# Issuing the inverse w transforms of two chunks together in a Fourier layer kernel

### What does this kernel compute?

```python
def spectral_conv(x, w1, w2):                       # x: b, c=32, h=64, w=64
    x_ft = jnp.fft.rfft2(x)
    out_ft = zeros(...)
    out_ft[:, :, :M1, :M2]  = einsum('bixy,ioxy->boxy', x_ft[:, :, :M1, :M2], w1)    # M1 = M2 = 12
    out_ft[:, :, -M1:, :M2] = einsum('bixy,ioxy->boxy', x_ft[:, :, -M1:, :M2], w2)
    return jnp.fft.irfft2(out_ft, s=(h, w))

h = layer_norm(x @ fc0_w + fc0_b, ln0_g, ln0_b)
for i in range(4):
    x1 = spectral_conv(h, w1r[i] + 1j * w1i[i], w2r[i] + 1j * w2i[i])
    x2 = einsum('bchw,oc->bohw', h, conv_w[i]) + conv_b[i]
    h = layer_norm(x1 + x2, ln_g[i], ln_b[i])       # over the 32 channels
    if i < 3:
        h = gelu(h)
h = gelu(h @ fc1_w + fc1_b); h = gelu(h @ fc2_w + fc2_b); h = (h @ fc3_w + fc3_b)[..., 0]
```

### What was edited?

The first parities of chunks 0 and 1 are both issued ahead of chunk 0's convolution. An even chunk then has only its convolution. At each odd chunk four halves are issued in a row: the second parity of the even chunk, the first parity of the chunk two ahead of that one, the second parity of the odd chunk, and the first parity of the chunk two ahead of it. The waits inside `half` are as before, and so are all other engines.

```diff
                     else:
                         if c == 0:
                             half(0, 0)
+                            half(1, 0)
                         for i in range(4):
                             mm = pe.matmul(bank[:, 128 * i:128 * i + 128], h[:, (u * S + 4 * c + i) * 128:(u * S + 4 * c + i) * 128 + 128],
                                            convw[:, layer, :] if l is None else convw[:, bass.ds(layer, 1), :], start=False, stop=False,
                                            skip_group_check=True)
-                        half(c, 1)
-                        if c + 1 < NCH:
-                            half(c + 1, 0)
+                        if c % 2:
+                            for k in (c - 1, c):
+                                half(k, 1)
+                                if k + 2 < NCH:
+                                    half(k + 2, 0)
                 if LAG <= c < NCH + LAG:
                     d = c - LAG
                     pe.wait_ge(main_free, m + d + 1)
```

### Where does the old version spend its time?

One profiled execution on the slowest core, in us unless ns is written; L12 is line 12 of the kernel. 1 busy time (PEld: TensorE's weight loads), 2 busy tenths in 40 slices (PEclk: granted clock), 3 DMA queues, 4 the chain that ended last, 5 costly groups with the idle time before them and its releaser, 6 DMA issues. The chain is left out here.

```text
span 980.5 us, 22808 instructions; the slowest of 8 cores (972.4 to 980.5 us)
## 1 busy us (share of the span) xinstructions
PE 837.5 (85%) x9527; PEld 574.0 (59%) x9527; DVE 512.9 (52%) x1120; ACT 493.4 (50%) x763; POOL 276.4 (28%) x203
## 2 busy tenths in 40 slices
PE   5798999899999899999899999997999962945546
PEld 3485777677777677777777877674222211533334
DVE  5665556856556856656856657564010012555435
ACT  0753746555645544745654754445888850421101
POOL 1701005735305634404743404434000005000010
PEclk9999999999999999999999999997999995967558
DMA  5004006004006004006004006100000000000000
GB/s 164 1 2 98 2 3 194 2 3 98 2 2 195 2 3 98 2 3 163 33 3 98 2 3 185 58 1 1 1 1 5 1 5 23 1 0 1 0 1 5
DMA packets 30261, 35.88 MB, mean 37 GB/s; under 512 B 27280, under 2 KB 27536, under 8 KB 28240
## 3 DMA queue, kind: packets, MB, share of 16 engines
q1 hardware_dynamic: 29708, 33.97, 13.0%
q0 software_dynamic: 384, 0.39, 0.2%
q10 hardware_dynamic: 68, 0.07, 0.0%
HBM read 24.59 MB, written 9.83 MB: 35 GB/s over the span
## 5 line engine op out<-in xcount | busy, mean ns | idle before, releaser
L871 ACT ACTIVATE h<-tp,consts 128x512 f32<-128x512 f32 x160 | 138.1, 870 | 76.8 <-PE tp L462 75.7
L896 POOL TENSOR_TENSOR rstd<-var,mhalf 128x16 f32<-128x16 f32 x48 | 139.8, 2913 | 6.3
L831 DVE TENSOR_REDUCE ssum<-sq 128x16 f32<-128x512 f32 x128 | 86.5, 681 | 57.0 <-ACT sq L860 56.5
L462 PE MATMUL tp<-consts,xn 128*128 128x128 f32 x640 | 105.0, 288 | 8.7 <-DVE xn L801 3.5
L449 PE MATMUL main<-convw,h 128*128 128x128 f32 x768 | 105.7, 281 | 0.0
L462 PEld LDWEIGHTS tp<-consts,xn 128*128 128x128 f32 x640 | 69.5, 142 | 61.7 <-issue 41.3
L860 ACT ACTIVATE sq<-main 128x512 f32<-128x512 f32 x96 | 57.3, 597 | 92.7 <-PE main L433 80.9
L449 PEld LDWEIGHTS main<-convw,h 128*128 128x128 f32 x768 | 94.1, 193 | 10.9 <-issue 10.9
L720 POOL TENSOR_SCALAR t_w<-t_w 128x1152 f32<-128x1152 f32 x8 | 25.0, 3127 | 247.0 <-DVE t_w L651 247.0
L433 PE MATMUL main<-zq,consts 64*128 64x256 f32 x384 | 87.5, 431 | 3.1 <-DVE xn L822 2.4
L399 PE MATMUL aux<-consts,yd 96*32 96x128 f32 x2048 | 70.0, 278 | 12.8 <-DVE zq L651 6.1
(11 more groups left out here) (266 smaller groups left out, 1510.2 us busy)
## 6 DMA issues: line engine op xcount, KB each, us to landing
mixw<-in_tok_mix SPq DMA_DIRECT2D x4, 2304.0 KB, 14.4
y_scratch<-t_w SPq DMA_DIRECT2D x64, 144.0 KB, 3.2
yd<-y_scratch SPq DMA_DIRECT2D x8, 1152.0 KB, 8.4
mixw<-in_block_consts SPq DMA_DIRECT2D x1, 3441.5 KB, 16.5
yd<-in_x SPq DMA_DIRECT2D x2, 384.0 KB, 7.4
consts<-in_tok_consts SPq DMA_DIRECT2D x1, 488.5 KB, 5.5
xs<-in_tok_raw SPq DMA_DIRECT2D x1, 368.5 KB, 3.5
gat<-tok,rows POOLq DMA_INDIRECT x12, 2.3
```

Source lines behind the costliest of these rows:

```text
L462: mm = pe.transpose(tp[0 if turns else d % 2][:, 128 * i:128 * i + 128], xn[:, d % 2, 128 * i:128 * i + 128], ident[:, :])
L831: dve.tensor_reduce(ssum[:, c % 4, :], sq[:, c % 2, :].rearrange("p (n c) -> p n c", c=CH), AX.X, ALU.add).then_inc(red_done, 1)
L871: act.activation(out, in_, fn, bias=gb[:, 1, stage:stage + 1] if l is None else gb[:, 1, bass.ds(stage, 1)], scale=gb[:, 0, stage:stage + ...
L896: pool.tensor_tensor(rstd[:, c % 4, :], var[:, c % 4, :], mhalf[:, :], ALU.pow).then_inc(rstd_done, 2)
```

### How long did it take before?

| | before |
|---|---|
| time, median of three (us) | 982.74 (979.92 to 1010.52) |
| the profiled execution's own time (us) | 982.27 |
| its span, slowest core (us) | 980.5 |
| cores (us) | 972.4 to 980.5 |
| PE busy | 837.5 us, 85% |
| VectorE (DVE) busy | 512.9 us, 52% |
| ScalarE (ACT) busy | 493.4 us, 50% |
| GpSimd (POOL) busy | 276.4 us, 28% |
| granted TensorE clock, slowest core | 0.93 of full speed |

### Faster or slower?

Change in run time: +8.4%.

| | before | after |
|---|---|---|
| time, median (us) | 981.94 | 1062.86 |
| ratio, with its 95% interval | | 1.0837 (1.0817 to 1.0856) |
| span, slowest core (us) | 980.5 | 1059.8 |
| PE busy (us, share of the span) | 837.5, 85% | 859.5, 81% |
| from the first half of the first stage to the first matmul of the MLP behind the last | 144.1 to 675.7: 531.6 us | 145.2 to 758.0: 612.8 us |

The kernel is 8.4% slower, 81 us, as forecast in direction and within the range. Each median is of four executions, one of which took some 3% longer than the rest; the ratio leaves these out. All of the difference lies in the eight stages and the forward transforms between them: 612.8 - 531.6 = 81.2 us. In kernel.py of after the lines behind the change are three higher: L433 is still the halves, L450 the convolution, L465 the transposes, L825 VectorE's scaling, L863 ScalarE's square, L874 its gelu.

A forecast was written before the change was run, and what follows sets the result against it. The prediction took TensorE to bound the kernel in the main part of the eight spectral stages: 982.7 + 70 (waits) + 4 (later chunks) - 10 (fewer switches) = 1047 us, range 1020 to 1068.

The forecast's parts named there:

- TensorE has no slack in the stages: Main part of the eight spectral stages: TensorE busy 26.00 of 26.00 us, so any wait there goes into the end.
- The chain of the wait: Last half of four needs a bank emptied after square, reduction and scaling: 2.85 us from the halves' start, 2.2 us idle.
- A saving of 0.15 us for two chunks: Fewer switches between 128-row convolution and 64-row inverse matmuls: 1.2 us a stage, about 10 us in all, up to 20 allowed.
- No wait at chunk 5: In each stage's pair closing at chunk 5, the scaling comes earlier in VectorE's order, so no TensorE wait falls due.
- Four waits of 2.2 us less eight savings of 0.15: Per stage: waits at chunks 7, 9, 11 and 13 cost 8.8 us; fewer matmul switches save 1.2 us.
- The sum: Whole kernel: 982.7 + 70 for waits + 4 for later chunks - 10 for fewer switches = 1047 us.
- 4 for late chunks: The later first chunk of each stage and the later chunk 14 add perhaps 4 us in all.
- The counter-case: Scalings run far enough ahead that the last half never waits; saved switches give 20 us, so 963 us; over 2% faster: 0.04.

### Why the forecast came out: two waits from one late chunk, and a clock that fell

The forecast was 1047 us (1020 to 1068); the measured time is 1062.9, from 981.9 before.

**The main cause.** TensorE runs in order and had no slack in the stages. The change closes each even chunk one chunk late, and right behind it issues a half into a bank that is only emptied once that chunk has been squared by ScalarE and reduced by VectorE. In each pair with chunk 5, 7, 9, 11 or 13 TensorE stands: the trace has 41 such waits with 54.3 us of idle time, against 2.4 us before, and a pair takes 7.01 us instead of 5.10. With the orders of ScalarE and VectorE fitted to the late chunk the kernel took 1010.7 us instead of 1062.9, and these waits were down to 10.3 us; so 52 of the 81 us hang on them, on the second wait that they covered and on the clock that fell behind them.

**TensorE has no slack in the stages: right.** It was busy for 26.00 of 26.00 us in a stage before, and the waits went into the end.

**The chain of the wait, forecast at 2.85 us from the first of the four halves to the last, of it 2.2 us lost: right.** Square, reduction and scaling came one behind another as forecast. The fourth half began 436.03 - 433.33 = 2.70 us after the first and 436.03 - 433.87 = 2.16 us after the third. Without the wait it would have begun with the third, as the halves run in twos.

**A saving of 0.15 us for two chunks, by fewer switches between the 128-row convolution and the 64-row halves: right in sign, sized too small.** No row of the kernel before gave this price. 7.01 - 2.16 = 4.85 us would be left without the wait, and with both orders fitted the pair took 4.87 us, against 5.10. So the grouping saves about 0.25 us a pair. A part of it shows as the reason says: there a convolution with transposes behind it took 0.90 us, one with halves behind it 0.99. The switches were not tried by themselves.

**No wait at chunk 5: wrong, and cheap.** VectorE was held up by its first Newton steps, which form the inverse root of the first chunks and come ahead of that scaling, and the fourth half waited 0.49 us there. So each stage has five waits, four of them long.

**Four waits of 2.2 us less eight savings of 0.15, so 8.8 - 1.2 = 7.6 us a stage: right, with some luck.** In the sixth stage, in which neither trace has a pair at the lower clock, the last half starts behind the first after 553.34 - 517.96 = 35.38 us before,

```profile
517.96 0.48 PE L433 MATMUL main<-zq,consts 64*128 64x256 f32 x1
...
553.34 0.48 PE L433 MATMUL main<-zq,consts 64*128 64x256 f32 x1
```

and after 614.32 - 571.35 = 42.97 us with the change:

```profile
571.35 0.48 PE L433 MATMUL main<-zq,consts 64*128 64x256 f32 x1
...
614.32 0.48 PE L433 MATMUL main<-zq,consts 64*128 64x256 f32 x1
```

7.59 us more, and eight stages would make 61. That it fits so well is luck in part: the fifth wait adds 0.49 us, and the saving, larger than forecast, takes about as much away.

**The sum, 70 us of waits, 4 for late chunks, less 10 saved, so +64, was 17 us short, since the clock was not in it.** The forecast took TensorE's clock as unchanged without a reason. From first to last half the eight stages take 70.9 us more, not 60, and the stretches behind them 10.2 more, against 4 for the late chunks. In the first stage one sees where the former comes from (window, its length, busy times of the engines, granted clock, DMA share, GB/s):

```profile
165.00:170.00 5.00, 3.44 (x28) 2.87 (x26) 2.99 (x12) 2.53 (x6) 1.04 (x3) 1.00 0.95 396
170.00:175.00 5.00, 4.98 (x28) 4.65 (x29) 1.38 (x2) 1.54 (x3) 4.87 (x3) 0.69 0.00 0
175.00:180.00 5.00, 3.42 (x17) 2.20 (x17) 2.67 (x4) 2.24 (x4) 1.00 (x1) 0.84 0.00 0
180.00:185.00 5.00, 5.00 (x25) 5.00 (x25) 3.56 (x12) 1.36 (x2) 0.00 (x0) 0.50 0.01 3
185.00:190.00 5.00, 3.43 (x21) 2.52 (x21) 2.89 (x4) 2.24 (x4) 1.44 (x2) 0.95 0.01 2
```

Behind pairs in which TensorE idles 1.57 us ahead of the fourth half, the granted clock falls from 1.00 to 0.50, the lower of its two levels (1.2 and 2.4 GHz). One pair there takes 186.23 - 175.97 = 10.26 us instead of 7.01:

```profile
175.97 0.48 PE L433 MATMUL aux<-zq,consts 64*128 64x256 f32 x1
...
186.23 1.13 PE L433 MATMUL main<-zq,consts 64*128 64x256 f32 x6
```

The Trainium skill states in "TensorE: Matmul & The Clock Gate", section "What's actually happening", that "the default state is throttled, and activity releases the throttle"; the trace agrees, 0.99 with TensorE full and 0.96 with the gaps. That the gaps were the reason was tested: with six more matmuls put into each wait the pairs kept their 7.01 us, the granted clock over the stages rose to 1.00, and the time fell from a ratio of 1.0837 to 1.0736, about 10 us, although the kernel did more. But gaps do not always do it: in the fourth and sixth stages the same gaps left the clock at 1.00. What the clock costs in all is an estimate from the rows: 0.99 - 0.96 = 0.03 of the 612.8 us, up to 18 us. Of this some 16 us stand in the stages, in seven pairs (8.6 to 10.3 us instead of 7.0 in the layers, 7.7 to 7.8 instead of 6.1 in the last stages) and two stage ends that took that much longer together than their like at the full clock. Without them the whole difference would be some 65 us, close to the 64 forecast, and that too is luck in part: the stages would give some 55 us, not 60, and the stretches behind them gave 10 in place of 4.

**The counter-case, scalings far enough ahead that no half waits, and so 963 us: wrong on two counts.** VectorE's order did not let them run ahead. And with the scalings put ahead on VectorE the changed kernel took 1025 us, not 963. A second wait stood behind the first: in ScalarE's order the gelu that frees the transposes' bank is queued behind the square of the late even chunk. With the first parity issued late, so that no bank was waited for, this wait was 31.9 us, and the kernel took 1036.7 us. The Trainium skill says in "PSUM — Partial Sum Buffer", section "Engine vs sequencer instructions", that the queues of ScalarE and VectorE are strict FIFO; the trace agrees, as ScalarE, idle for 3.27 us until the late chunk was there to be squared, began the gelu only 0.49 us after that square's start, and TensorE stood idle for 1.02 us waiting for it. Fitting ScalarE's order alone gave 1060.1 us, nothing: the longer wait covered the shorter.

**What stays open.** With both orders fitted the kernel is still 2.9% slower than before. The traces show 21.9 us of this behind the last halves of the stages, where VectorE's scalings and copies come later. VectorE's new order costs 0.95% in the old kernel too, and lengthens these stretches there by 9.1 us; the cause of the rest was not taken apart further.

### To carry to other kernels

When matmuls are moved in an in-order program, write down for each what its wait needs, and follow that back to the last thing issued ahead of it: here a half moved by one chunk turned a wait that had long been fulfilled into one of 2.2 us. A chunk finished later holds up not only who reads it but all that stands behind it in its readers' queues, and the longer of two such waits hides the other, so removing one shows less than its size. When TensorE gets gaps, look at the granted clock too: in six of the eight stages the gaps cost more than their length. Not every gap did: with the odd chunk's first parity issued late TensorE stood idle for 54.8 us, and the clock stayed at 1.00.

### What was not expected of the hardware?

More work made the kernel faster: six more matmuls in each of some forty gaps brought the granted clock of the stages from 0.96 to 1.00 and the time from 1062.9 to 1052.7 us. And a 64-row half that runs alone, as with the odd chunk's first parity issued late, holds TensorE for 0.62 us, the time of two that run side by side (0.63 us).
